# Decay attention: the exponents of four heads from one product

## The chip, the cores and the metric

The kernel runs on one core of one Trainium2 chip. The metric is the device time of one execution in microseconds (us). The engines are called PE (TensorE, the matrix products; PEld is its weight load), DVE (VectorE), ACT (ScalarE), POOL (GpSimd) and SP (SyncE, which here only issues DMAs).

## The reference, cut to what matters

Four stages follow one another on the same x of 2 × 1024 tokens and 128 features, each adding its result to x: differential attention, a mixture of experts, decay attention, and the experts again. Only the decay attention is touched:

```python
q = elu(x @ Wq) + 1;  k = elu(x @ Wk) + 1;  v = x @ Wv      # x layer-normed; 16 heads of 64
a = sigmoid(x @ Wa + ba + 2.0)                              # a decay for each token and head
# scan over the tokens, for each head:
S = a * S + k (outer) v;   z = a * z + k
out = (q . S) / (q . z + 1e-6)
x = x + out @ Wo
```

In chunks of 128 tokens the scan becomes products. With L, the running sum of log a within a chunk, the weight of key s for query n in one head is (k_s · q_n) · exp(L_n − L_s) for s ≤ n and 0 for others. What comes from earlier chunks is q · S, times exp(L_n).

## The kernel before, in words

`decay_attention` works on 16 chunks (`NT`; 8 to a sequence) of 128 tokens. It starts with a layer norm of its own (`layer_norm` with the tag d_ln): DVE finds mean and variance, normalises 16 tiles into XN (L94), PE transposes them and forms the logits of the decays (`decay_logits`, L1315, four tiles behind each quarter). In that block POOL runs `constants()`: it fills ones, triu, pick, LT, S, V1 and KTZ. At the end of the block all engines meet.

Then each engine runs its own queue over the chunks, in an order written out by hand and kept by semaphores. A chunk has four slots i = 0 to 3, each of four heads. In slot i PE runs `decays` for the next slot (products into LB, PSUM), `across_chunks` (q · S into OX), `within_chunk` (weights WB times V1 into OI) and `scores` (into AT) for the next slot. Between the slots it runs the projections, transposes, state products and the output product of neighbouring chunks.

The exponent of four heads goes through four engines. PE: `decays`, four bf16 products with pick (stationary, 128 × 128 for one head) and LT (moving, 128 columns), where LT has 48 rows that matter: L transposed, split in three bf16 parts. This puts L_n of one head in all 128 rows of LB. ACT: `exp_decay`, four activations of 128 columns, with the bias −L_s of the head from nlc, into DM. POOL: `mask`, zeros where s > n. DVE: `weigh`, AT times DM into WB.

Before the loop, L is found by a product with triu and split in three bf16 parts, Lp; PE transposes Lp for four chunks at a time into two PSUM banks (`LTP`), and ACT copies these to LT. POOL copies −L to nlc for two chunks, and then in `x_copy` for each later one.

Other steps that the prediction names: ACT's `exp_` (Relu into enegs, Exp into etmp) and DVE's `elu` form keys and queries; DVE's `combine` adds the two parts of the result, `reciprocals` (L1748, L1750) follows the last of a chunk, `update` keeps the state S, and POOL's `divide`, `keys_decayed` and `state_decayed` scale by the reciprocals and decays. DVE's order in a chunk (`step`) is

```python
combine(t, b, 1)
weigh(t, 2)
update(t, 0)
combine(t, b, 2)
weigh(t, 3)
if not last:
    elu_queries(n, nb)
combine(t, b, 3)
reciprocals(t, b)
if not last:
    weigh(n, 0)
```

Of the kernel before, what the change touches and what calls it, by code (L numbers as in the profile page):

```python
# [1219 lines left out]
def decay_attention(nc, X, ident, identb, weights):  # L1220

    NT, CPS, D, H, DH = 16, 8, 128, 16, 64
# [4 lines left out]
    with ExitStack() as ctx:  # L1227
        def sb(name, shape, dt=F32):
            return ctx.enter_context(nc.sbuf_tensor("d_" + name, shape, dt))
# [4 lines left out]
        XNT = sb("XNT", [P, NT * P])  # L1234
# [4 lines left out]
        LT = sb("LT", [P, NT, P], BF16)  # L1239
# [4 lines left out]
        la, L, nL, eL, wk, rem = (sb(n, [P, NT, H]) for n in ("la", "L", "nL", "eL", "wk", "rem"))  # L1244
# [3 lines left out]
        zz, mz, ez, lz = (sb(n, [P, NT, H]) for n in ("zz", "mz", "ez", "lz"))  # L1248
        Lp = sb("Lp", [P, NT, 3, H], BF16)
        Lr = sb("Lr", [P, NT, H])  # L1250
        xc = sb("xc", [P, 2, P])
        nlc = sb("nlc", [P, 2, H])
        etmp = sb("etmp", [P, 4, 512])
        enegs = sb("enegs", [P, 4, 512])
# [8 lines left out]
        O = sb("O", [P, 2, H, VW])  # L1263
        rd = sb("rd", [P, H])
# [3 lines left out]
        def psum(name, shape):  # L1268
# [8 lines left out]
                 "sd_done", "supd_done", "masked")  # L1277
# [3 lines left out]
         sd_done, supd_done, masked) = map(sem, names)  # L1281

        ZP, LP, TP = LB[:].rearrange("p h n -> p (h n)"), OI, OX
        LTP = (AT[0:3 * H].rearrange("p h n -> p (h n)"), SU[0:3 * H, :])
        (const_d, z_done, step_d, mz_ready, ez_ready, ez1_ready, lz_ready, la_ready, l_done, rem_ready, l_ready, e_ready,
         lp_ready, lt_done, lt_copied, nl_ready, nlc_ready, cut_ready) = map(
            sem, ("const", "z_done", "step", "mz_ready", "ez_ready", "ez1_ready", "lz_ready", "la_ready", "l_done",
                  "rem_ready", "l_ready", "e_ready", "lp_ready", "lt_done", "lt_copied", "nl_ready", "nlc_ready",
                  "cut_ready"))

        def constants():
            nc.gpsimd.memset(ones[:], 1.0).then_inc(const_d, 1)
            nc.gpsimd.memset(triu[:], 1.0).then_inc(const_d, 1)
            nc.gpsimd.memset(pick1[:], 0.0).then_inc(const_d, 1)
            nc.gpsimd.wait_ge(const_d, 3)

            nc.gpsimd.affine_select(out=triu[:], in_=triu[:], compare_op=ALU.is_ge, fill=0.0, base=0,
                                    pattern=[[1, P]], channel_multiplier=-1).then_inc(const_d, 1)
            for part in range(3):
                if part:  # L1300
                    nc.gpsimd.wait_ge(const_d, 4 + part)
# [3 lines left out]
            nc.gpsimd.wait_ge(const_d, 7)  # L1305
            nc.gpsimd.tensor_copy(pick[:], pick1[:].unsqueeze(2).to_broadcast([P, H, P])).then_inc(const_d, 1)
            nc.gpsimd.memset(LT[:].bitcast(U32), 0).then_inc(const_d, 1)
            nc.gpsimd.memset(S[:], 0.0).then_inc(const_d, 1)
            nc.gpsimd.memset(V1[:], 1.0).then_inc(const_d, 1)
            nc.gpsimd.memset(KTZ[:], 0.0).then_inc(const_d, 1)  # L1310
# [17 lines left out]
        with nc.Block() as block:  # L1328
            @block.tensor
            def _(pe):  # L1330
# [194 lines left out]
            def _(act):  # L1525
                def exp_(n, k, j):

                    act.wait_ge(proj_done, n * 6 + (j + 1))
                    if from_(n, 1):
                        act.wait_ge(elu_done, n * 4 + (k - 3))  # L1530
                    nc.scalar.activation(enegs[:, k], PA[:, j % 2], ACT.Relu, scale=-1.0).then_inc(neg_done, 1)
                    act.wait_ge(neg_done, n * 4 + (k + 1))
                    nc.scalar.activation(etmp[:, k], enegs[:, k], ACT.Exp, scale=-1.0).then_inc(exp_done, 1)
# [81 lines left out]
                act.wait_ge(nlc_ready, 2)  # L1615
# [9 lines left out]
            def _(pool):  # L1625
                def x_copy(n, b):
                    if from_(n, 2):

                        pool.wait_ge(proj_done, (n - 1) * 6)
                        pool.wait_ge(expd_done, (n - 1) * 4)  # L1630
                    nc.gpsimd.tensor_copy(xc[:, b], XNT[:, bass.ds(n * P, P)])
                    nc.gpsimd.tensor_copy(nlc[:, b], nL[:, bass.ds(n, 1), :].rearrange("p o h -> p (o h)"))\
                      .then_inc(xc_ready, 1)
# [70 lines left out]
            def _(dve):  # L1704
# [63 lines left out]
                def step(t, b, last=False):  # L1768
# [9 lines left out]
                    weigh(t, 2)  # L1778
                    update(t, 0)
# [29 lines left out]
                nc.vector.tensor_scalar_mul(nL[:], L[:], -1.0).then_inc(nl_ready, 1)  # L1809
# [5 lines left out]
                nc.vector.tensor_tensor(Lp[:, :, 2], Lr[:], Lp[:, :, 1], ALU.subtract).then_inc(lp_ready, 1)  # L1815
# [5 lines left out]
                dve.wait_ge(cut_ready, 4)  # L1821
                elu_queries(0, 0)
# [92 lines left out]
```

## Time and profile before

| | |
|---|---|
| time, median of 3 runs | 1272.67 us (1271.67 to 1273.79) |
| the profiled execution | 1272.21 us, its span 1270.2 us |
| busy over the span | PE 1062.8 us, DVE 760.0, ACT 743.9, POOL 452.3 |
| mean granted TensorE clock | 0.904 of full speed |
| decay attention, within the span | from 720.7 us (its layer norm) to 1102.4 us (the last sum), its loop from about 760 us |

Times in the rows below are microseconds from the start of the span. A timeline row gives start, duration, engine, line, operation, output<-inputs, shape and count, and in brackets how long the engine had been idle, and for what. Instructions of the same kind that follow one another are merged in one row. Matmul records are pipelined: the difference of two starts tells more than a duration.

### The profile page before, as it was taken

To read this page: it belongs to the slowest core of one execution; us is meant where nothing else is said; L and a number is where in the kernel's file an instruction comes from. 1 tells how busy PE (TensorE), PEld (TensorE's weight loads), DVE (VectorE), ACT (ScalarE), POOL (GpSimd) and SP (SyncE) were. 2 spreads that over 40 slices of the span, in tenths; PEclk is the share of its full clock that TensorE was granted. 3 is DMA by queue.
4 is the path that set the end of the run, shared out by engine and by line. 5 is a ranking of instruction groups with operands and counts; after the bars stand their busy time and mean duration, and the time that the engine had idled before them with its cause. 6 is when DMAs were issued, how large, how long until landed. Compare 5 with 4: busy or idle time off the path is not lost. (4 is left out here: it accounts for less than half of the span.)

```text
span 1270.2 us, 26889 instructions
## 1 busy us (share of the span) xinstructions
PE 1062.8 (84%) x10226; PEld 752.3 (59%) x10226; DVE 760.0 (60%) x1517; ACT 743.9 (59%) x1493; POOL 452.3 (36%) x597
## 2 busy tenths in 40 slices
PE   5269999999899886665999279999999999669994
PEld 3113333333333334565999157888888888559994
DVE  6288899888888835964333535555545454563333
ACT  5207888888888882222666265666666666216663
POOL 5202112112211223422676414343434343315762
PEclk9659999999999997756999679999999999859997
DMA  3510011011101006021111200000000000011114
GB/s 91 188 54 27 27 28 52 27 28 43 35 27 29 26 2 203 1 61 52 48 49 49 75 1 2 1 1 2 2 1 2 1 2 2 9 34 41 49 48 120
DMA packets 37821, 48.85 MB, mean 38 GB/s; under 512 B 9728, under 2 KB 20480, under 8 KB 37696
## 3 DMA queue, kind: packets, MB, share of 16 engines
q1 hardware_dynamic: 31552, 34.81, 9.1%
q0 software_dynamic: 4992, 10.23, 2.8%
q8 instruction: 84, 1.38, 0.4%
q10 hardware_dynamic: 1152, 2.10, 0.4%
q14 instruction: 41, 0.34, 0.1%
HBM read 32.13 MB, written 14.55 MB: 37 GB/s over the span
## 5 line engine op out<-in xcount | busy, mean ns | idle before, releaser
L551 ACT ACTIVATE PB<-S 128x512 f32<-128x512 f32 x576 | 310.2, 598 | 119.9 <-PE S L474 116.6
L592 DVE TENSOR_REDUCE mx<-S 128x2 f32<-128x1024 f32 (+1 forms) x192 | 207.3, 1127 | 21.1 <-PE S L460 21.0
L566 POOL TENSOR_SCALAR_AFFINE_SELECT PB<-PB 128x512 f32<-128x512 f32 x128 | 78.9, 634 | 362.5 <-ACT PB L551 362.5
L507 PE MATMUL PV<-PB,VP 128*32 128x256 f32 (+2 forms) x2560 | 180.7, 369 | 18.0 <-ACT OT L541 17.0
L1192 DVE TENSOR_TENSOR m_hs<-m_gs,m_UP 128x512 f32<-128x512 f32 x78 | 53.6, 687 | 157.9 <-ACT m_gs L1052 155.8
L460 PE MATMUL S<-W 48*128 48x512 bf16 (+3 forms) x640 | 97.6, 337 | 36.6 <-DVE mx L571 22.2
L474 PE MATMUL S<-W 50*128 50x512 bf16 (+3 forms) x768 | 121.8, 328 | 1.0
L507 PEld LDWEIGHTS PV<-PB,VP 128*32 128x32 f32 x2560 | 53.7, 108 | 87.1 <-issue 55.3
L913 POOL DMA_INDIRECT m_xs<-xn_rows,m_source x78 | 75.6, 970 | 81.3 <-DVE m_source L1167 58.1
L460 PEld LDWEIGHTS S<-W 48*128 48x128 bf16 x640 | 27.2, 96 | 127.6 <-issue 46.8
L1058 ACT ACTIVATE m_wgu<-W 128x1024 f32 x78 | 82.5, 1058 | 30.1 <-DVE m_etab L1172 28.9
L919 POOL DMA_INDIRECT yd_rows<-m_ys,m_target x78 | 76.8, 985 | 60.8 <-DVE m_ys L1199 60.8
L582 DVE TENSOR_REDUCE mx<-S 128x8 f32<-128x1024 f32 x64 | 78.3, 1223 | 21.5 <-PE S L453 20.7
L1568 ACT ACTIVATE d_DM<-d_LB,d_nlc 128x128 f32<-128x128 f32 x256 | 72.4, 367 | 24.8 <-PE d_LB L1397 24.3
L999 PE MATMUL m_GP<-m_xt,m_wgu 128*128 128x128 f32 x624 | 84.9, 280 | 1.8 <-ACT m_xt L1048 1.8
L1008 PE MATMUL m_YP<-W,m_hs 128*128 x624 | 82.8, 276 | 2.1 <-DVE m_ys L1199 1.2
L999 PE MATMUL m_UP<-m_xt,m_wgu 128*128 128x128 f32 x624 | 83.7, 278 | 0.0
L999 PEld LDWEIGHTS m_GP<-m_xt,m_wgu 128*128 128x128 f32 x624 | 77.7, 196 | 3.3 <-issue 3.3
L1638 POOL TENSOR_TENSOR d_gate<-ident 128x1 f32<-128x1 f32 x64 | 12.4, 193 | 188.7 <-ACT d_DM L1568 188.7
L1008 PEld LDWEIGHTS m_YP<-W,m_hs 128*128 128x128 f32 x624 | 75.8, 192 | 3.0 <-issue 3.0
L999 PEld LDWEIGHTS m_UP<-m_xt,m_wgu 128*128 128x128 f32 x624 | 77.4, 195 | 0.0
L1411 PE MATMUL d_AT<-d_QT,d_KTZ 128*128 128x128 f32 x512 | 71.6, 283 | 0.0
(260 smaller groups left out, 2065.1 us busy)
## 6 DMA issues: line engine op xcount, KB each, us to landing
W<-qk_parts SPq DMA_DIRECT2D x224, 32.0 KB
qk_parts<-OT SPq DMA_DIRECT2D x24, 256.0 KB
W<-qk_parts SPq DMA_DIRECT2D x32, 96.0 KB
W<-qk_parts SPq DMA_DIRECT2D x32, 64.0 KB
W<-in_L_ffn_w_gate SPq DMA_DIRECT2D x1, 2048.0 KB, 9.1
W<-in_L_ffn_w_up SPq DMA_DIRECT2D x1, 2048.0 KB, 15.4
xn_rows<-m_XN SPq DMA_DIRECT2D x8, 256.0 KB, 2.3
m_GB<-yd_rows SPq DMA_DIRECT2D x8, 256.0 KB, 5.6
```

The source lines that it names most:

```text
L460: ins = nc.tensor.matmul(S1[:, b, a, 256 * k:256 * k + w], QS[base:base + KR, s, h, qb * P:(qb + 1) * P], KS[base:base + KR, s, h, c * 512 ...
L474: ins = nc.tensor.matmul(S2[:, j % 3, col:end], KS[base:base + KM, s, h, kb * P:(kb + 1) * P], QS[base:base + KM, s, h, q0:q0 + end - col] ...
L507: ins = nc.tensor.matmul(PV[32 * u:32 * u + 32, shift + col:shift + end], VP[:, g, kb, u // 2, :], PB[:, slot, col:end], start=(kb == 0 an ...
L551: nc.scalar.activation(PB[:, j % NPB, :], S2[:, j % 3, :], ACT.Exp, scale=SC).then_inc(exp_done, 1)
L566: nc.gpsimd.affine_select(out=tri, in_=tri, compare_op=ALU.is_ge, fill=0.0, base=0, pattern=[[0, U], [1, P]], channel_multiplier=-1).then_ ...
L582: nc.vector.reduce_max(mx[:, g % 2, 2].rearrange("p a h q -> p (a h) q")[:, :, q:q + 2], S1[:, b].rearrange("p a (h j k) -> p (a h) j k", ...
L592: nc.vector.reduce_max(mx[:, g % 2, c, :, heads[0], qb], S1[:, b, :, 0:w], AX.X)\
L913: pool.indirect_dma_start(out=xs[:, s % XB], out_offset=None, in_=XD[:, :], in_offset=bass.IndirectOffsetOnAxis(ap=source[:, s:s + 1], axi ...
L919: pool.indirect_dma_start(out=YD[:, :], out_offset=bass.IndirectOffsetOnAxis(ap=target[:, s:s + 1], axis=0), in_=ys[:, s % 2], in_offset=N ...
L999: last = nc.tensor.matmul(H[:, s % 2, j * P:(j + 1) * P], wgu[:, s % 2, k, j * P:(j + 1) * P], xt[:, s % 2], start=True, stop=True)
L1008: last = nc.tensor.matmul(YP[:, 0:P], hs[:, s % 2, j * P:(j + 1) * P], WD[:, bass.ds(e, 1), j, :].rearrange("p o d -> p (o d)"), start=(j ...
L1058: nc.scalar.activation(wgu[:, s % 2], W3[:, 0:2 * n].rearrange("p (k e f) -> p k e f", k=2, e=E) [:, :, bass.ds(e, 1), :].rearrange("p k o ...
```

## The change

PE now forms the whole exponent L_n − L_s for four heads in one product. The stationary operand is NLT[0:112] of the chunk: rows 0 to 63 are ones, rows 64 to 111 the three parts of −L, transposed. The moving operand is LQ, 112 rows × 512 columns for a slot: rows 0 to 47 hold LT times the selector pick, so that the ones pick up L_n of the right head; rows 64 to 111 hold the selector itself, so that it picks −L_s. ACT then needs one activation of 512 columns without a bias.

For this DVE forms LQ for each chunk (`queries_decay`, 48 × 2048 bf16, two chunks ahead, two before the loop), Lp gets seven slots of 16 columns (three parts, zeros, three negated parts), the transposes give 112 rows, and ACT copies each PSUM bank twice, to LT and to NLT. POOL's constants get three more selects, two fills of LQ and ones in NLT, and lose the zeros in LT. The nlc copies go. Buffers for the start are laid over O, and enegs has two parts instead of four.

```diff
-        LT = sb("LT", [P, NT, P], BF16)
+        LT = sb("LT", [3 * H, NT, P], BF16)
+        NLT = sb("NLT", [P, NT, P], BF16)
+        LQ = sb("LQ", [P, 2, H, P], BF16)
...
-        Lp = sb("Lp", [P, NT, 3, H], BF16)
+        Lp = sb("Lp", [P, NT, 7, H], BF16)
...
-            for part in range(3):
-                if part:
-                    nc.gpsimd.wait_ge(const_d, 4 + part)
+            for m, part in enumerate((0, 1, 2, 4, 5, 6)):
+                if m:
+                    nc.gpsimd.wait_ge(const_d, 4 + m)
                 nc.gpsimd.affine_select(out=pick1[:], in_=pick1[:], compare_op=ALU.not_equal, fill=1.0,
                                         base=-H * part, pattern=[[-1, H]],
                                         channel_multiplier=1).then_inc(const_d, 1)
...
             nc.gpsimd.tensor_copy(pick[:], pick1[:].unsqueeze(2).to_broadcast([P, H, P])).then_inc(const_d, 1)
-            nc.gpsimd.memset(LT[:].bitcast(U32), 0).then_inc(const_d, 1)
+            nc.gpsimd.wait_ge(const_d, 11)
+            for b in range(2):
+                nc.gpsimd.tensor_copy(LQ[:, b], pick[:]).then_inc(const_d, 1)
+            nc.gpsimd.memset(NLT[0:64], 1.0).then_inc(const_d, 1)
             nc.gpsimd.memset(S[:], 0.0).then_inc(const_d, 1)
...
                     if i or from_(t, 1):
                         pe.wait_ge(expd_done, t * 4 + i)
-                    for j in range(4):
-                        last = nc.tensor.matmul(LB[:, j], pick[:, 4 * i + j],
-                                                LT[:, bass.ds(t, 1), :].rearrange("p o n -> p (o n)"),
-                                                start=True, stop=True)
-                    last.then_inc(lb_done, 1)
+                    if i == 0:
+                        pe.wait_ge(lq_ready, t + 1)
+                    nc.tensor.matmul(LB[:].rearrange("p h n -> p (h n)"), NLT[0:7 * H, t],
+                                     LQ[0:7 * H, b, 4 * i:4 * i + 4].rearrange("p h n -> p (h n)"),
+                                     start=True, stop=True).then_inc(lb_done, 1)
...
+                    if n * 4 + k >= 2:
+                        act.wait_ge(exp_done, n * 4 + k - 1)
+                    nc.scalar.activation(enegs[:, k % 2], PA[:, j % 2], ACT.Relu, scale=-1.0).then_inc(neg_done, 1)
...
-                    for j in range(4):
-                        h = 4 * i + j
-                        last = nc.scalar.activation(DM[:, i % 2, j], LB[:, j], ACT.Exp, bias=nlc[:, b, h:h + 1])
-                    last.then_inc(expd_done, 1)
+                    nc.scalar.activation(DM[:, i % 2], LB[:], ACT.Exp).then_inc(expd_done, 1)
...
-                    nc.scalar.activation(LT[0:3 * H, 4 * q:4 * q + 4].rearrange("p t n -> p (t n)"), LTP[q % 2], ACT.Copy)\
-                      .then_inc(lt_copied, 1)
+                    nc.scalar.activation(LT[:, 4 * q:4 * q + 4].rearrange("p t n -> p (t n)"), LTP[q % 2][0:3 * H], ACT.Copy)
+                    nc.scalar.activation(NLT[4 * H:7 * H, 4 * q:4 * q + 4].rearrange("p t n -> p (t n)"),
+                                         LTP[q % 2][4 * H:7 * H], ACT.Copy).then_inc(lt_copied, 1)
...
+                def queries_decay(n, b):
+                    if n >= 2:
+                        dve.wait_ge(lb_done, (n - 1) * 4)
+                    nc.vector.tensor_tensor(LQ[0:3 * H, b], LT[:, n].unsqueeze(1).to_broadcast([3 * H, H, P]),
+                                            pick[0:3 * H], ALU.mult).then_inc(lq_ready, 1)
...
                     weigh(t, 2)
+                    if t + 2 < NT:
+                        queries_decay(t + 2, b)
                     update(t, 0)
...
-                nc.vector.tensor_tensor(Lp[:, :, 2], Lr[:], Lp[:, :, 1], ALU.subtract).then_inc(lp_ready, 1)
+                nc.vector.memset(Lp[:, :, 3], 0.0)
+                chain.link(nc.vector.tensor_tensor(Lp[:, :, 2], Lr[:], Lp[:, :, 1], ALU.subtract))
+                nc.vector.tensor_scalar_mul(Lp[:, :, 4:7], Lp[:, :, 0:3], -1.0).then_inc(lp_ready, 1)
                 dve.wait_ge(e_ready, 4)
...
                 dve.wait_ge(cut_ready, 4)
+                dve.wait_ge(lt_copied, NT // 4)
+                queries_decay(0, 0)
+                queries_decay(1, 1)
                 elu_queries(0, 0)
```

## Rows read from the trace of the kernel before

**Rows 1.** Busy us of each engine (instructions) by stretch, granted clock, DMA.
```profile
760.00:781.00 21.00, 20.15 (x156) 17.30 (x154) 8.96 (x17) 13.51 (x34) 7.39 (x13) 0.92 0.00 1
...
884.00:905.00 21.00, 20.61 (x184) 17.72 (x182) 10.88 (x23) 13.27 (x33) 9.28 (x14) 1.00 0.01 2
```
**Rows 2.** Groups by line and shape, 760 to 1092: busy us, mean ns, idle before.
```profile
L1568 ACT ACTIVATE d_DM<-d_LB,d_nlc 128x128 f32<-128x128 f32 x256 | 72.4, 367 | 24.8 <-PE d_LB L1397 24.3 <-issue 0.5
...
L1533 ACT ACTIVATE d_etmp<-d_enegs 128x512 f32<-128x512 f32 x60 | 37.8, 630 | 1.9
```
**Rows 3.** Timeline of PE, slot 1 of a steady chunk.
```profile
914.22 0.59 PE L1333 MATMUL d_PA<-d_WK,d_xc 128*128 128x512 f32 x1
...
914.65 0.39 PE L1397 MATMUL d_LB<-d_LT,d_pick 128*128 128x128 bf16 x4
...
914.87 0.67 PE L1423 MATMUL d_OX<-d_S,d_QT 128*128 128x130 f32 x4
...
915.04 0.50 PE L1423 MATMUL d_OX<-d_S,d_QT 128*128 128x130 f32 x3
...
915.37 1.00 PE L1431 MATMUL d_OI<-d_V,d_WB 128*128 128x65 f32 x8
```
**Rows 4.** Timeline of all engines, between two chunks.
```profile
908.68 0.63 POOL L1640 TENSOR_SCALAR_AFFINE_SELECT d_DM<-d_DM 128x512 f32<-128x512 f32 x1
908.99 0.35 DVE L1748 TENSOR_SCALAR d_rd<-d_O 128x16 f32<-128x16 f32 x1
...
909.54 0.63 DVE L1730 TENSOR_TENSOR d_WB<-d_AT,d_DM 128x512 f32<-128x512 f32 x1
...
910.23 0.19 PEld L1431 LDWEIGHTS d_OI<-d_V,d_WB 128*128 128x128 f32 x1
```
**Rows 5.** Line 1748: duration ns least, median, most; first and last start.
```profile
L1748 DVE TENSOR_SCALAR d_rd<-d_O x16: 174/356/359, 781.6 to 1093.3; 128x16 f32<-128x16 f32 x16
```
**Rows 6.** Timeline of the stage's layer norm: POOL, DVE and PE.
```profile
722.04 0.54 POOL L1302 TENSOR_SCALAR_AFFINE_SELECT d_pick<-d_pick 128x16 f32<-128x16 f32 x2 [0.46 <-POOL d_pick L1302]
722.65 1.89 POOL L1306 CAST d_pick<-d_pick 128x2048 bf16<-128x2048 f32 x1
...
728.07 3.65 POOL L1310 MEMSET d_KTZ<- 128x4096 f32 x1
...
728.19 3.67 DVE L94 TENSOR_SCALAR d_etmp<-X,d_ln_mv,d_ln_rstd 128x128 f32<-128x128 f32 x2
...
735.85 1.73 PE L1315 MATMUL d_LB<-d_WA,d_XNT 128*128 128x16 f32 x8
...
742.05 0.52 POOL L1687 COPY d_xc<-d_XNT 128x128 f32<-128x128 f32 x2 [10.33 <-SPq L1328]
```
**Rows 7.** Groups of DVE by line and shape, whole span.
```profile
L1160 DVE TENSOR_TENSOR m_place_oh<-m_lane_no,m_placeb 128x1024 bf16<-128x1024 bf16 x8 | 5.0, 683 | 0.0
...
L94 DVE TENSOR_SCALAR a_XN<-X,lna_mv,lna_rstd 128x128 f32<-128x128 f32 x16 | 4.2, 342 | 0.0
...
L1154 DVE TENSOR_TENSOR m_marks<-m_slot_no,m_slotb 128x1248 bf16<-128x1248 bf16 x2 | 1.6, 807 | 0.1
```
**Rows 8.** Timeline of the loop's start: ACT and PE.
```profile
757.68 0.57 ACT L1612 ACTIVATE d_LT<-d_AT 48x512 bf16<-48x512 f32 x1
...
759.25 0.58 ACT L1612 ACTIVATE d_LT<-d_SU 48x512 bf16<-48x512 f32 x1
...
760.11 1.77 PE L1411 MATMUL d_AT<-d_QT,d_KTZ 128*128 128x128 f32 x8
```
**Rows 9.** Timeline of PE and DVE, slots 2 and 3 of a chunk.
```profile
905.95 1.00 PE L1431 MATMUL d_OI<-d_V,d_WB 128*128 128x65 f32 x8
...
920.66 0.39 PE L1397 MATMUL d_LB<-d_LT,d_pick 128*128 128x128 bf16 x4
...
922.43 0.43 DVE L1737 TENSOR_TENSOR d_ox<-d_OX,d_eL 128x260 f32<-128x260 f32 x1 [2.66 <-PE d_OI L1431]
...
927.17 1.00 PE L1431 MATMUL d_OI<-d_V,d_WB 128*128 128x65 f32 x8
```

More of the change, by code:

```diff
@@ L1242, in decay_attention @@
         ones = sb("ones", [P, P])
-        la, L, nL, eL, wk, rem = (sb(n, [P, NT, H]) for n in ("la", "L", "nL", "eL", "wk", "rem"))
+        la, L, eL, wk = (sb(n, [P, NT, H]) for n in ("la", "L", "eL", "wk"))
         dec = sb("dec", [P, NT, HP])
@@ L1247, in decay_attention @@
         V1 = sb("V1", [P, 2, H, VW])
-        zz, mz, ez, lz = (sb(n, [P, NT, H]) for n in ("zz", "mz", "ez", "lz"))
-        Lp = sb("Lp", [P, NT, 3, H], BF16)
-        Lr = sb("Lr", [P, NT, H])
+        Lp = sb("Lp", [P, NT, 7, H], BF16)
         xc = sb("xc", [P, 2, P])
-        nlc = sb("nlc", [P, 2, H])
         etmp = sb("etmp", [P, 4, 512])
-        enegs = sb("enegs", [P, 4, 512])
+        enegs = sb("enegs", [P, 2, 512])
         Kn = sb("Kn", [P, 2, H * DH])
@@ L1263, in decay_attention @@
         O = sb("O", [P, 2, H, VW])
+        zz, mz, ez, lz, rem, Lr = (O[:].rearrange("p b h v -> p (b h v)")[:, m * NT * H:(m + 1) * NT * H]
+                                   .rearrange("p (t h) -> p t h", h=H) for m in range(6))
         rd = sb("rd", [P, H])
@@ L1276, in decay_attention @@
                  "ox_ready", "comb_done", "rd_step", "rd_ready", "yn_done", "wo_done", "x_added", "su_done", "ks_done",
-                 "sd_done", "supd_done", "masked")
+                 "sd_done", "supd_done", "masked", "lq_ready")
         (xc_ready, proj_done, elu_done, v_done, exp_done, yt_done, yt_copied, kt_done,
@@ L1280, in decay_attention @@
          ox_ready, comb_done, rd_step, rd_ready, yn_done, wo_done, x_added, su_done, ks_done,
-         sd_done, supd_done, masked) = map(sem, names)
+         sd_done, supd_done, masked, lq_ready) = map(sem, names)
         ZP, LP, TP = LB[:].rearrange("p h n -> p (h n)"), OI, OX
-        LTP = (AT[0:3 * H].rearrange("p h n -> p (h n)"), SU[0:3 * H, :])
+        LTP = (AT[0:7 * H].rearrange("p h n -> p (h n)"), SU[0:7 * H, :])
         (const_d, z_done, step_d, mz_ready, ez_ready, ez1_ready, lz_ready, la_ready, l_done, rem_ready, l_ready, e_ready,
-         lp_ready, lt_done, lt_copied, nl_ready, nlc_ready, cut_ready) = map(
+         lp_ready, lt_done, lt_copied, cut_ready) = map(
             sem, ("const", "z_done", "step", "mz_ready", "ez_ready", "ez1_ready", "lz_ready", "la_ready", "l_done",
-                  "rem_ready", "l_ready", "e_ready", "lp_ready", "lt_done", "lt_copied", "nl_ready", "nlc_ready",
-                  "cut_ready"))
+                  "rem_ready", "l_ready", "e_ready", "lp_ready", "lt_done", "lt_copied", "cut_ready"))
         def constants():
@@ L1304, in constants @@
                                         channel_multiplier=1).then_inc(const_d, 1)
-            nc.gpsimd.wait_ge(const_d, 7)
+            nc.gpsimd.wait_ge(const_d, 10)
             nc.gpsimd.tensor_copy(pick[:], pick1[:].unsqueeze(2).to_broadcast([P, H, P])).then_inc(const_d, 1)
-            nc.gpsimd.memset(LT[:].bitcast(U32), 0).then_inc(const_d, 1)
+            nc.gpsimd.wait_ge(const_d, 11)
+            for b in range(2):
+                nc.gpsimd.tensor_copy(LQ[:, b], pick[:]).then_inc(const_d, 1)
+            nc.gpsimd.memset(NLT[0:64], 1.0).then_inc(const_d, 1)
             nc.gpsimd.memset(S[:], 0.0).then_inc(const_d, 1)
@@ L1530, in exp_ @@
                         act.wait_ge(elu_done, n * 4 + (k - 3))
-                    nc.scalar.activation(enegs[:, k], PA[:, j % 2], ACT.Relu, scale=-1.0).then_inc(neg_done, 1)
+                    if n * 4 + k >= 2:
+                        act.wait_ge(exp_done, n * 4 + k - 1)
+                    nc.scalar.activation(enegs[:, k % 2], PA[:, j % 2], ACT.Relu, scale=-1.0).then_inc(neg_done, 1)
                     act.wait_ge(neg_done, n * 4 + (k + 1))
-                    nc.scalar.activation(etmp[:, k], enegs[:, k], ACT.Exp, scale=-1.0).then_inc(exp_done, 1)
+                    nc.scalar.activation(etmp[:, k], enegs[:, k % 2], ACT.Exp, scale=-1.0).then_inc(exp_done, 1)
                 def v_copy(n, b, c):
@@ L1630, in x_copy @@
                         pool.wait_ge(expd_done, (n - 1) * 4)
-                    nc.gpsimd.tensor_copy(xc[:, b], XNT[:, bass.ds(n * P, P)])
-                    nc.gpsimd.tensor_copy(nlc[:, b], nL[:, bass.ds(n, 1), :].rearrange("p o h -> p (o h)"))\
-                      .then_inc(xc_ready, 1)
+                    nc.gpsimd.tensor_copy(xc[:, b], XNT[:, bass.ds(n * P, P)]).then_inc(xc_ready, 1)
                 def mask(t, i):
@@ L1687, in _ @@
                     nc.gpsimd.tensor_copy(xc[:, n], XNT[:, n * P:(n + 1) * P]).then_inc(xc_ready, 1)
-                pool.wait_ge(nl_ready, 1)
-                for n in range(2):
-                    nc.gpsimd.tensor_copy(nlc[:, n], nL[:, n, :]).then_inc(nlc_ready, 1)
                 pool.wait_ge(cut_ready, 4)
@@ L1808, in _ @@
                                         L[:].rearrange("p t h -> p (t h)"), ALU.subtract).then_inc(rem_ready, 1)
-                nc.vector.tensor_scalar_mul(nL[:], L[:], -1.0).then_inc(nl_ready, 1)
                 elu_keys(0, 0)
```

1 line of the change is left out of this document (removed).

## The prediction

> **What bounds the kernel now.** First the busy time by stretches: in the decay loop PE is busy for 20.61 of 21 us, ACT for 13.27 and DVE for 10.88 [rows 1]. The exponents are thus not the bound, though the 256 of them take ACT 72.4 us [rows 2]; a shorter ACT can't shorten the loop by itself.
>
> Next PE's instructions in one slot of a steady chunk [rows 3]. Four products of 128 columns pass in 914.87 − 914.65 = 0.22 us, 0.056 each. Behind them the first step of the across-chunk group lasts 915.04 − 914.87 = 0.17, the other three (915.37 − 915.04)/3 = 0.11. I read the difference as a weight load that could not hide behind so short a product: 0.055 us is lost in each slot.
>
> Then the one place where PE is not the bound, the within-chunk product of slot 0 [rows 4]. Its weight load starts at 910.23, right behind weigh on DVE (909.54 + 0.63 = 910.17). There DVE's chain (elu, combine, reciprocals, weigh) is as long as PE's own work, and PE loses up to 0.08 us: the load's 0.19 less the 0.11 of a step of the product ahead, beside which it could run. In the chain `reciprocals` at L1748 takes 0.35 us while POOL masks (908.68 to 909.31). Its shortest is 0.174, in the last chunk, where POOL idles [rows 5].
>
> Last the two starts of the stage, which no loop hides. In its layer norm a pair of normalisations on DVE that started at 728.19 ended at 731.86, with POOL's KTZ fill (728.07 to 731.72) [rows 6], while the first layer norm of the kernel took 0.342 for each [rows 7]. So DVE stands while POOL fills. (By the Trainium skill, GPSIMD Engine Reference, Specifications, GpSimd's SBUF interfaces are shared with VectorE, and contend with VectorE instructions in a two-port mode or with two SBUF inputs. The trace agrees: 3.67 us.) And the loop's first scores start at 760.11, behind the four copies to LT [rows 8].
>
> **The change, part by part.** The profiled execution took 1272.21 us, 0.46 below the median of 1272.67; the sum is made against it.
>
> *1. POOL's constants, which DVE waits for.* Three more selects on pick1 cost about 1.0 us (two passed in 0.54, and each waits for the one before). The two fills of LQ copy 2048 elements each; the nearest row, the cast to pick with as many, took 1.89: 3.8 us. NLT's fill has 2048 bf16 elements, at the pace of KTZ's (3.65 for 4096) 1.8; LT's, of 1024 words, is dropped, 0.9. Together 5.7, so the KTZ fill ends at 737.4 instead of 731.7 [rows 6]. POOL has cover for it: it idled 10.33 us ahead of 742.05. DVE has none. At each end of a POOL instruction two normalisations got through, like the pair above; with ends at about 727.5, 729.4, 731.1, 732.0, 733.8 and 737.4, twelve of sixteen are done only then. The third quarter's transposes on PE end at 738.0 instead of 735.85, and all that PE did from there until the block ended still lies ahead: **+2.3 us** with the last quarter's small delay. Bounds: 0, if copies are quick or DVE gets in between; 5.7, if nothing gets in before KTZ's end. I take 2.3, as the trace shows two at an end.
>
> *2. The start of the loop.* ACT makes eight copies of 48 × 512 instead of four, one every 0.49 us from 757.68 on (759.25 was the fourth, behind a wait): the last ends at 757.68 + 7 × 0.49 + 0.58 = 761.69 [rows 8]. Only then DVE forms LQ for chunks 0 and 1, and `elu_queries(0, 0)` stands behind both. The trace has no such product. All-bf16 ones took 0.683 for 1024 elements and 0.807 for 1248 [rows 7], 0.00055 an element: 1.25 for 2048, 1.17 where one follows another. Bounds: 1.17, and 2.5, four times the 512-element product of 0.63 [rows 4]. So LQ(0) is there at 762.97, LQ(1) at 764.14, the first elu of the queries some 0.65 later, and the first scores start at 764.80 instead of 760.11 [rows 8]: **+4.7 us**, and +7.2 at 2.5 a product. What follows in chunk 0 hangs on these scores. (The Trainium skill, VectorE: DVE Perf Modes, the perf-mode tier table, gives 1.224 for such a product of 2048; by it the start would cost 4.65.) The granted clock is 0.92 over 760 to 781 [rows 1], so PE spends (1 − 0.92) × 21 × 2 = 3.4 us of it at the lower level, 1.2 GHz, after it stood idle ahead of 760; that costs up to 1.7 us. With a longer idle ahead, the low stretch may miss that work or last again as long: −1.7 to +1.7, and I take 0.
>
> Costed at nothing: the longer split of L on DVE (a small fill and a negation of 768 elements, 0.5 us at most) is hidden, as ACT comes to the copies only at 757.68, behind its other work. With that cover gone it costs 0.5. The dropped nlc copies free POOL, which idles. The new wait on exp_done in ACT is for work two places ahead on ACT itself.
>
> *3. The loop, PE.* One product of 512 columns streams as many columns as four of 128: 0.215, half of the f32 step of L1333, which streams twice (914.65 − 914.22 = 0.43) [rows 3]. It saves 0.01, and behind it the weight load is hidden, 0.11 instead of 0.17. That makes 0.06 a slot. Slots 1 and 2 issue theirs in PE's own stretch: 0.12 a chunk. The other two products lie beside DVE's chain, and pay only if that chain shortens.
>
> *4. The loop, DVE's chain.* One exponent of 512 columns without bias takes ACT about 0.6 (0.630 for L1533's of that size) instead of 72.4/64 = 1.13 [rows 2]. So the mask that now runs from 908.68 to 909.31 ends at 908.79, and L1748 at 908.99 meets an idle POOL: 0.17 instead of 0.35 [rows 4, 5]. The chain is 0.18 shorter, PE's own way 0.12, and most of the loss of 0.08 goes: 0.18 a chunk. Parts 3 and 4 give 0.30 a chunk, 4.2 us in fourteen chunks and 0.4 in the first two: **−4.6 us**. Bounds: −2.0 if the chain stays as long, −5.2 if every slot pays in full.
>
> *5. The loop, DVE's new product.* `queries_decay` waits until the chunk's fourth product is done, about 921.05 (920.66 + 0.39). Behind it in DVE's queue stand update, combine of slot 2 and weigh of slot 3; DVE idled 2.66 us ahead of that combine, at 922.43 [rows 9]. LQ is then written until 922.3, update until 923.2, combine until 924.1 (two parts each, like the 0.43 of that row), and weigh until 924.8, or 925.6 with waits between them. PE takes that weigh at 927.17, so 1.6 us of cover are left, and 0.3 if the product takes 2.5: nothing. Beyond that cover each 0.1 us would cost 1.4 us in fourteen chunks.
>
> Sum: 1272.2 + 2.3 + 4.7 − 4.6 = 1274.6 us; set on the median 1275.1. I forecast **1274.8**.
>
> **The rivals.** *A, as summed*, with an own range of 1273.2 to 1276.4: chance 0.52.
>
> *B, DVE's chain stays as long*: L1748 meets other POOL work, or weigh comes late. The loop gives back 2.0: 1277.2. For it, two paths of equal length meet at slot 0; against it, the 0.174 of rows 5. Chance 0.18.
>
> *C, the start costs more*: LQ's products go at the pace of the 0.63 row (+2.5), or the low clock covers chunk 0 twice (+1.7): 1276.3 to 1277.1. Against it: rows 7 are of the same types. Chance 0.08.
>
> *D, the constants stay covered*: the layer norm ends as before, 1272.3. For it: no copy from bf16 to bf16 is in the trace, and it may be quicker than the cast. Chance 0.14.
>
> *E, faster, by the merged product itself*: if it cost PE next to nothing, a slot would save 0.22 + 0.055 = 0.28; slots 1 and 2 give 0.56 and the other two, with the chain, 0.18 + 0.08 a chunk, 12.3 us in fifteen: 1266.9. It decides from about 0.23 a slot on, where 15 × (0.46 + 0.18) passes 7.0 + 2.5. Against it: at 0.056 for 128 columns the old products leave little but the columns, which stay [rows 3]. Chance 0.08. The Trainium skill (TensorE: Matmul & The Clock Gate, Back-to-back issue gap) puts the spacing in a stream of loads and products at about 81 ns for 128 columns and 131 for 512. By that, an estimate, a slot saves 4 × 81 − 131 = 193 ns and the 55 behind it, the loop 10 us, and the time would be 1269; the 56 ns here speak against its first figure.
>
> **How the numbers follow.** 0.2%, 2.5 us, is about what a measurement of this kernel can tell from no change. A lies around +2.4, on both sides of that: 0.30 same, 0.22 slower. B and C are slower (0.26); D is same (0.12) or just faster (0.02); E is faster. So faster 0.10, same 0.42, slower 0.48. The range leaves out E and the upper ends of B and C: 1272.0 to 1278.0.
>
> **What would show it.** The KTZ fill ends near 737.4, and the copies that stood at 742.05 start some 2.3 us later; else part 1 is wrong. The first scores come 4.7 us later against those. Steps of 0.11 behind the product of 512 columns; L1748 near 0.17; from the within-chunk product of slot 3 to the next one 20.9 us instead of 927.17 − 905.95 = 21.22 [rows 9]. About 21.1 there means B, under 20.6 E. If PE waits for weigh in slot 3, part 5 is wrong and the forecast too low.

## The result, and the profile after

The changed kernel took 1283.58 us (1281.62 to 1285.9) against 1272.59 us before: ratio 1.0083, 95% interval [1.0068, 1.0098], 11.0 us slower. The forecast was 1274.8, 2.1 us slower, which by the prediction's own 2.5 us can't be told from no change, with a range to 1278.0. Slower it was, but by five times as much.

The profiled execution of after lasted 14.4 us longer than that of before. Four events cut both into stretches: GpSimd's first fill of the decay stage, its first copy of the layer norm's result, the first scores, the last weighing. Before has the first and the last of them (timeline of POOL and DVE; the second row is the sixteen normalisations, the rest is in [rows 6, 8]) at:

```profile
720.66 0.20 POOL L1292 MEMSET d_ones<- 128x128 f32 x1 [13.97 <-SPq L50]
726.93 8.01 DVE L94 TENSOR_SCALAR d_etmp<-X,d_ln_mv,d_ln_rstd 128x128 f32<-128x128 f32 x16
1090.47 0.69 DVE L1730 TENSOR_TENSOR d_WB<-d_AT,d_DM 128x512 f32<-128x512 f32 x1
```

The same timeline of after, from the first fill to the first copy, with PE's transposes at L113:

```profile
725.12 0.20 POOL L1294 MEMSET d_ones<- 128x128 f32 x1 [13.87 <-SPq L50]
...
730.10 3.73 POOL L1311 COPY d_LQ<-d_pick 128x2048 bf16<-128x2048 bf16 x2
...
730.63 14.54 DVE L94 TENSOR_SCALAR d_etmp<-X,d_ln_mv,d_ln_rstd 128x128 f32<-128x128 f32 x16
733.77 1.80 POOL L1312 MEMSET d_NLT<- 64x2048 bf16 x1
...
738.19 3.50 POOL L1315 MEMSET d_KTZ<- 128x4096 f32 x1
...
741.83 1.81 PE L113 MATMUL d_PA<-ident,d_etmp 128*128 128x128 f32 x7 [9.23 <-DVE d_etmp L94]
...
752.22 0.53 POOL L1689 COPY d_xc<-d_XNT 128x128 f32<-128x128 f32 x2 [10.53 <-SPq L1333]
```

and of after's start of the loop (PE's products for the values stand ahead of it) and its last weighing:

```profile
758.87 3.61 PE L1338 MATMUL d_PA<-d_WV,d_xc 128*128 128x512 f32 x4 [1.57 <-DVE d_Kn L1707]
...
768.96 0.57 ACT L1616 ACTIVATE d_LT<-d_AT 48x512 bf16<-48x512 f32 x1
...
773.20 0.59 ACT L1617 ACTIVATE d_NLT<-d_SU 48x512 bf16<-48x512 f32 x1
...
773.90 2.35 DVE L1735 TENSOR_TENSOR d_LQ<-d_LT,d_pick 48x2048 bf16<-48x2048 bf16 x2 [9.53 <-ACT d_NLT L1617]
...
775.26 0.59 PE L1403 MATMUL d_LB<-d_LQ,d_NLT 112*128 112x512 bf16 x1 [3.43 <-DVE d_LQ L1735]
...
776.18 1.27 DVE L1707 SCALAR_TENSOR_TENSOR d_QT<-d_PA,d_etmp 128x512 f32<-128x512 f32 x2
...
777.00 2.05 PE L1416 MATMUL d_AT<-d_QT,d_KTZ 128*128 128x128 f32 x8 [1.15 <-DVE d_QT L1707]
...
1103.86 0.69 DVE L1729 TENSOR_TENSOR d_WB<-d_AT,d_DM 128x512 f32<-128x512 f32 x1
```

Differences of these starts, in us, with a second execution of the changed kernel that was profiled among the experiments (its spans are worked out in the same way):

| stretch | before | after | after, again |
|---|---|---|---|
| span's start to the stage's first fill | 720.66 | 725.12 | 720.29 |
| first fill to first copy (layer norm) | 21.39 | 27.10 | 27.08 |
| first copy to first scores | 18.06 | 24.78 | 23.77 |
| first scores to last weighing (loop) | 330.36 | 326.86 | 329.76 |
| last weighing to the end | 179.75 | 180.74 | 180.84 |
| span | 1270.22 | 1284.60 | 1281.75 |

The first line is no part of the change: no line ahead of the stage was touched, and the second execution reaches it 0.37 us earlier than before. Over all profiles of this study it lay between 718.6 and 725.1. Without it the change costs 14.38 − 4.46 = 9.9 us in the first profile and 11.53 + 0.37 = 11.9 us in the second, around the 11.0 of the medians. It is lost in the layer norm (5.7), at the start of the loop (6.7 and 5.7) and behind the loop (1.0), and the loop gives back 3.5 and 0.6.

The steady loop itself did what it should. PE's timeline in after: the merged product, the across-chunk group behind it, and the within-chunk product of slot 3 in two chunks; then the row of the reciprocals' first instruction over 830 to 1070 (ns least, median, most; first and last start):

```profile
894.62 0.38 PE L1403 MATMUL d_LB<-d_LQ,d_NLT 112*128 112x512 bf16 x1
894.84 0.61 PE L1428 MATMUL d_OX<-d_S,d_QT 128*128 128x130 f32 x4
895.29 0.89 PE L1436 MATMUL d_OI<-d_V,d_WB 128*128 128x65 f32 x7
...
921.95 1.00 PE L1436 MATMUL d_OI<-d_V,d_WB 128*128 128x65 f32 x8
...
942.88 1.00 PE L1436 MATMUL d_OI<-d_V,d_WB 128*128 128x65 f32 x8
```
```profile
L1754 DVE TENSOR_SCALAR d_rd<-d_O x11: 174/174/176, 841.3 to 1050.6; 128x16 f32<-128x16 f32 x11
```

A chunk takes 942.88 − 921.95 = 20.93 us, 0.29 less than [rows 9]. The merged product passes in 0.22, as the four did; behind it the across-chunk group takes 0.45 instead of the 0.50 of [rows 3]. The reciprocals' first instruction takes 174 ns, as in the last chunk of before [rows 5].

Part of what the loop gained was spent again on TensorE's clock. Windows of ten us (busy us of PE, PEld, DVE, ACT, POOL; granted clock; DMA), of before and of the second execution of after, each from ten us behind the first copy on:

```profile
752.00:762.00 10.00, 5.58 (x49) 4.76 (x49) 1.51 (x6) 8.77 (x20) 3.33 (x4) 0.92 0.00 0
762.00:772.00 10.00, 10.00 (x71) 7.64 (x70) 5.67 (x11) 5.08 (x13) 4.26 (x7) 0.91 0.01 2
```
```profile
757.00:767.00 10.00, 3.80 (x37) 3.19 (x35) 0.22 (x5) 9.70 (x20) 2.91 (x2) 0.96 0.00 0
767.00:777.00 10.00, 6.45 (x27) 5.84 (x28) 5.09 (x7) 2.11 (x4) 2.57 (x5) 0.50 0.00 0
777.00:787.00 10.00, 10.00 (x63) 6.98 (x62) 4.53 (x8) 4.51 (x8) 2.79 (x4) 0.85 0.01 2
...
797.00:807.00 10.00, 10.00 (x75) 7.62 (x74) 5.14 (x10) 3.50 (x7) 4.42 (x5) 0.83 0.02 3
```

In the second execution of after ScalarE makes the eight copies from 763.1 to 767.9. PE works 3.80 of the ten us of the first window, and the next ten us run wholly at 0.50, the lower level of 1.2 GHz. In the first profile it came at the same place: the decay product at 775.26 above takes 0.59 where the one in the loop takes 0.38. In before the clock averages 0.92 and 0.91 over the same place. A second low stretch, in the last of these windows, came in the second of the two executions alone; why stays open.

This accounts for the two different loops. Taken over windows of one us in the 40 us behind the first scores, PE worked 3.4 us at the lower level in before, 6.0 in after and 12.2 in the second execution (its busy time times (1 − clock) × 2). At half the clock half of that time is lost, by estimate; without it the loops of the table take 328.7, 323.9 and 323.7 us, and both profiles of after give back 4.8 to 5.0.

### The profile page after: what moved, and what is told of

Its sections match the earlier page's. It is cut to its first block and busy times, and to the rows that moved or that the text cites. A ratio compares the mean times of both kernels' runs of the same rounds, so it can differ in the third digit from the quotient of the medians.

```text
span 1284.6 us, 26344 instructions
## 1 busy us (share of the span) xinstructions
PE 1067.2 (83%) x10034; PEld 750.8 (58%) x10034; DVE 780.2 (61%) x1534; ACT 712.0 (55%) x1305; POOL 458.4 (36%) x586
## 5 line engine op out<-in xcount | busy, mean ns | idle before, releaser
L1048 ACT ACTIVATE m_xt<-m_XT 128x128 f32<-128x128 f32 x78 | 21.7, 278 | 85.8 <-PE m_XT L990 85.7
```

## The experiments

Theory T1: the loss lies in the three places of the table, each with its own cause (GpSimd's fills; the order at the start; the low clock behind PE's idle time), and the loop's gain is real. The rivals stand in the expectations. All edits are to the changed kernel. First it was run again, unchanged:

> The changed kernel, not edited, as the base of the others and for a second profile of it. T1 (the loss lies where the first profile of it shows it: +5.7 us in the layer norm that runs beside GpSimd's fills, +6.7 us from there to the first scores, -4.5 us in the loop): 1283 us, layer-norm loss and start as in the first profile, and the 4.46 us by which that profile was already late at the stage's layer norm shrink or vanish, as no line ahead of it was changed. R1 (the 4.46 us belong to the change, by where its buffers lie or by the clock that the stage before leaves): they stay at 4 us or more.

1284.66 us, ratio to before 1.0088 [1.0069, 1.0108]; the table holds its profile. T1 holds for the layer norm and the start (5.7 each), and 4.46 became −0.37, so R1 falls. Of the loop's −4.5 only −0.6 came, with the longer time at the lower clock.

**Fills off GpSimd.**

```
-            for b in range(2):
-                nc.gpsimd.tensor_copy(LQ[:, b], pick[:]).then_inc(const_d, 1)
-            nc.gpsimd.memset(NLT[0:64], 1.0).then_inc(const_d, 1)
+        (behind the sixteen normalisations, on VectorE)
+            dve.wait_ge(const_d, 11)
+            for b in range(2):
+                nc.vector.tensor_copy(LQ[:, b], pick[:])
+            nc.vector.memset(NLT[0:64], 1.0)
```

> Only the two fills of the queries' decay operand and the ones of the negated logs are taken from GpSimd and put on VectorE behind its sixteen normalisations, where it is idle while the transposes end. T1 (no normalisation gets through while GpSimd runs fills back to back): GpSimd's list ends 9.2 us earlier, the sixteen normalisations span about 8 us instead of 14.5, the first copies of the layer norm's result come 5.3 to 5.7 us earlier; 1277.6 to 1278.4 us. R2 (the layer norm was late because of the low TensorE clock or of the run, not of the fills): the span of the normalisations stays near 14 us and the time within 1 us of the changed kernel's.

1274.34 us, 1.0016 [0.9995, 1.0038]. Its timeline of the layer norm:

```profile
720.16 0.20 POOL L1298 MEMSET d_ones<- 128x128 f32 x1 [13.92 <-SPq L50]
...
724.62 3.14 DVE L89 TENSOR_SCALAR d_ln_ve<-d_ln_mv 128x16 f32<-128x16 f32 x1
...
727.68 3.53 POOL L1315 MEMSET d_KTZ<- 128x4096 f32 x1
...
728.33 6.61 DVE L94 TENSOR_SCALAR d_etmp<-X,d_ln_mv,d_ln_rstd 128x128 f32<-128x128 f32 x16
734.86 1.28 DVE L1327 COPY d_LQ<-d_pick 128x2048 bf16<-128x2048 bf16 x2
...
741.96 0.52 POOL L1696 COPY d_xc<-d_XNT 128x128 f32<-128x128 f32 x2 [10.75 <-SPq L1340]
```

First fill to first copy: 741.96 − 720.16 = 21.80 us, against 27.1 with the fills on GpSimd and 21.39 before. T1 holds, with 5.3 us, and R2 falls. The profiled execution is shorter by as much (1278.55 against 1283.79 us). The median fell by 10 us, below the expected 1277.6; the two intervals leave room for 5, and where the rest comes from stays open.

**Gaps between the fills.** GpSimd keeps them all, and waits for the end of each (`nc.gpsimd.wait_ge(const_d, 12 + b)` and so on, five waits).

> GpSimd keeps all its fills, but waits for the end of each before it issues the next. T1 in its strong form (VectorE gets in only where GpSimd stops between two instructions): one or two normalisations get through at each of the five ends, the 9.8 us wait splits into waits of one fill each (3.7, 3.7, 1.8, 1.0, 1.8, 3.5), and since ten of sixteen are then done ahead of the last fill, the layer norm ends 1 to 3 us earlier than in the changed kernel: 1280.5 to 1282.5 us. R3 (a normalisation stands for as long as any fill of GpSimd runs, gap or none, because it needs longer than the gap): 1283 to 1285 us, and again two normalisations at most before the last fill ends.

1282.0 us, 1.0061 [1.0040, 1.0082]. The first three normalisations in after, and the first eight here, by the timeline of DVE in a window that ends ahead of KTZ's end or start:

```profile
730.63 11.21 DVE L94 TENSOR_SCALAR d_etmp<-X,d_ln_mv,d_ln_rstd 128x128 f32<-128x128 f32 x3
```
```profile
727.90 8.29 DVE L94 TENSOR_SCALAR d_etmp<-X,d_ln_mv,d_ln_rstd 128x128 f32<-128x128 f32 x8
...
736.10 3.54 POOL L1319 MEMSET d_KTZ<- 128x4096 f32 x1
```

In after the second and third normalisations end only at 730.63 + 11.21 = 741.84, with KTZ's fill (738.19 + 3.50). With gaps eight are through at 736.19, as KTZ's fill begins (the expectation said ten). First fill to first copy takes 24.5 us, 2.6 less than in after. So in after one normalisation got past the five borders between fills issued back to back, and here one or two got past each place where GpSimd stopped. R3 falls.

**Early start.** VectorE forms the first queries first, then both decay operands after the first pair of copies; TensorE's first decay product goes ahead of the first scores.

```
-                dve.wait_ge(lt_copied, NT // 4)
+                elu_queries(0, 0)
+                dve.wait_ge(lt_copied, 1)
                 queries_decay(0, 0)
                 queries_decay(1, 1)
-                elu_queries(0, 0)
...
-                pe.wait_ge(lt_copied, NT // 4)
                 decays(0, 0, 0)
+                pe.wait_ge(lt_copied, NT // 4 - 1)
                 scores(0, 0, 0)
```

> Only the order at the start of the loop is changed: VectorE forms the first queries ahead of the two decay operands, the operands wait for the first pair of the eight copies alone (they read chunks 0 and 1), TensorE's first decay product goes ahead of the first scores, and these wait for six of the eight copies, which free their bank. T1 (+6.7 us at the start is made of the copies' longer chain and of both operands standing between copies and queries): the first scores start about 4.4 us earlier and the first weighing 3.5 to 4 us earlier behind the layer norm; 1279.6 to 1280.2 us. R4 (the start is bound by the low clock of TensorE in chunk 0, or by the copies alone): 1282 us or more.

1277.43 us, 1.0017 [1.0000, 1.0034]. The first copy stood at 749.98; the timeline of its start:

```profile
767.23 2.35 DVE L1735 TENSOR_TENSOR d_LQ<-d_LT,d_pick 48x2048 bf16<-48x2048 bf16 x2 [0.39 <-ACT d_NLT L1617]
...
769.69 2.08 PE L1416 MATMUL d_AT<-d_QT,d_KTZ 128*128 128x128 f32 x8 [0.57 <-ACT d_NLT L1617]
```

First scores 769.69 − 749.98 = 19.7 us behind the copy, 4.1 and 5.1 earlier than in the two profiles of after. T1 holds for the start; R4 falls. The median fell by 7 us, below the expected 1279.6. From there to the last weighing it takes 327.4, between the two profiles of after.

**TensorE kept busy.** 27 products of 512 bf16 columns that nobody reads, into the bank LB, where TensorE waits for the copies.

```
                     last.then_inc(lt_done, 1)
+                    for j in range((0, 10, 3, 14)[q]):
+                        nc.tensor.matmul(LB[:].rearrange("p h n -> p (h n)"), identb[:],
+                                         pick[:, 0:4].rearrange("p h n -> p (h n)"), start=True, stop=True)
```

> The changed kernel with 27 products of 512 bf16 columns, which nobody reads, in the places where TensorE waits for the eight copies: 10 behind the second group of LT products, 3 behind the third, 14 behind the last. Nothing of the result changes. T1 for the 10 to 14 us at half the clock that all profiles of the changed kernel show from 18 to 20 us behind the layer norm on, and that of before shows for 3.4 us alone (it follows TensorE's idle stretch ahead of the first decay product): that stretch shrinks to 3.4 us or goes, the first weighing comes within 1 us of where it was, and chunks 0 and 1 are 1.5 to 3 us shorter; 1280.5 to 1282.5 us. R7 (the half clock there has another cause): the stretch stays and the time too, or grows by the products' own time, 1284 us or more.

1278.5 us, 1.0034 [1.0018, 1.0049]. Its windows, from the same place as those of after, and the last output product behind the loop, in the first profile of after and here:

```profile
757.00:767.00 10.00, 7.58 (x56) 4.80 (x56) 0.31 (x5) 9.70 (x20) 2.91 (x2) 1.00 0.00 0
767.00:777.00 10.00, 8.04 (x45) 5.19 (x44) 5.79 (x8) 3.01 (x6) 2.57 (x5) 1.00 0.00 0
777.00:787.00 10.00, 9.61 (x82) 8.13 (x82) 6.19 (x11) 5.75 (x11) 4.84 (x7) 1.00 0.01 2
```
```profile
1112.28 3.75 PE L1394 MATMUL d_SU<-d_WO,d_YTS 128*128 128x128 f32 x16 [0.73 <-issue]
```
```profile
1103.74 2.02 PE L1394 MATMUL d_SU<-d_WO,d_YTS 128*128 128x128 f32 x16 [0.73 <-issue]
```

The low stretch is gone. The first scores come when they came (23.8 us behind the copy), and from them to the last weighing it takes 324.47 us: 5.3 less than the second profile of after, 5.9 less than before, of which fifteen chunks at 0.30 make 4.5, and before's own 3.4 us at the lower level most of the rest. R7 falls. The end behind the last weighing fell too, to 178.6 us from 180.8, which T1 did not foresee and which brings the time below the expected 1280.5. Most of this is the clock as well: the last output product ran at the upper level, 2.02 us, against 3.75 in both profiles of after, and ended 10.1 us behind the last weighing instead of 12.2 and 12.3. Why the clock fell later there stays open.

**The loop's parts.** Three runs undo one part each, and one adds work: four exponents of 128 columns without bias; the same with a bias (a column of zeros); four products of 128 columns; and half of `queries_decay`'s product done a second time, from chunk 2 on, ahead of it.

```
-                    nc.scalar.activation(DM[:, i % 2], LB[:], ACT.Exp).then_inc(expd_done, 1)
+                    for j in range(4):
+                        last = nc.scalar.activation(DM[:, i % 2, j], LB[:, j], ACT.Exp)
+                    last.then_inc(expd_done, 1)
```
```
+                        last = nc.scalar.activation(DM[:, i % 2, j], LB[:, j], ACT.Exp, bias=zb[:, 0:1])
```
```
+                        last = nc.tensor.matmul(LB[:, j], NLT[0:7 * H, t], LQ[0:7 * H, b, 4 * i + j],
+                                                start=True, stop=True)
```
```
+                        nc.vector.tensor_tensor(LQX[:], LT[:, n].unsqueeze(1).to_broadcast([3 * H, 8, P]),
+                                                pick[0:3 * H, 0:8], ALU.mult)
```

> The product of 512 columns stays, but its exponents are taken by four instructions of 128 columns, still without bias. T1 (the loop's 0.30 us a chunk come from two sources: about 0.12 from the single product, about 0.18 from ScalarE and VectorE's chain, which the single exponential shortens): the chunk period rises from 20.93 to about 21.1 us, the instruction that starts the reciprocals takes 356 ns again instead of 174 ns; 1286 to 1287 us. R5 (the whole of it comes from the product): 20.93 us and no change. R6 (the whole of it from the exponential): 21.2 us, 1288 us.

> The product of 512 columns stays; its exponents are taken by four instructions of 128 columns, each with a bias, which here is a column of zeros: the form that the kernel before has. T2 (formed after the run with four exponents without bias moved nothing: what shortens the chain is that the bias is gone, 0.157 us from one to the next instead of 0.25, and not that four became one): the group takes 1.1 us again, the mask ends some 0.3 us later, the reciprocals' first instruction stands at 356 ns in place of 174 ns, the chunk period is 21.02 to 21.12 us, 1.3 to 2.7 us over the loop; 1286 us. R6 (neither the bias nor the number of exponents matters to the loop): 20.93 us.

> The single exponential stays, but the exponents come from four products of 128 columns with the same 112 stationary rows, one to a head. T1: the chunk period rises by about 0.12 us to 21.05 us, as the four take 0.22 us as one does and the first of the work behind them loses 0.055 us at each of the places where it is on the path; the reciprocals' first instruction stays at 174 ns; about 1285 us. R5 (the whole loop gain comes from the product): 21.2 us. R6: 20.93 us.

> The product that forms a chunk's decay operand on VectorE is done one and a half times: half of it once more, ahead of it, into a buffer that nobody reads, some 0.6 us a chunk. T1 (1.6 us of VectorE's cover are left there, as the prediction says): chunk period 20.93 us, time as the changed kernel. R9 (the operand is on the path, or next to it): the period grows by up to 0.6 us, 8 us in all.

In this order: 1285.25 us, 1.0077 [1.0052, 1.0103]; 1287.28, 1.0107 [1.0080, 1.0134]; 1287.37, 1.0103 [1.0082, 1.0125]; 1282.82, 1.0079 [1.0051, 1.0107]. The medians can't tell these apart; the rows of the reciprocals' first instruction can, over 830 to 1070, with the exponents' group (830 to 1050: busy, mean ns, idle before) of the first two:

```profile
L1756 DVE TENSOR_SCALAR d_rd<-d_O x11: 175/175/176, 841.0 to 1050.3; 128x16 f32<-128x16 f32 x11
...
L1574 ACT ACTIVATE d_DM<-d_LB 128x128 f32<-128x128 f32 x168 | 32.4, 280 | 17.7 <-PE d_LB L1403 17.7
```
```profile
L1757 DVE TENSOR_SCALAR d_rd<-d_O x11: 353/355/358, 839.0 to 1050.1; 128x16 f32<-128x16 f32 x11
...
L1575 ACT ACTIVATE d_DM<-d_LB,d_zb 128x128 f32<-128x128 f32 x168 | 47.5, 366 | 14.2 <-PE d_LB L1404 14.2
```
```profile
L1755 DVE TENSOR_SCALAR d_rd<-d_O x11: 174/174/176, 839.2 to 1050.6; 128x16 f32<-128x16 f32 x11
```
```profile
L1758 DVE TENSOR_SCALAR d_rd<-d_O x12: 174/174/175, 834.7 to 1064.9; 128x16 f32<-128x16 f32 x12
```

The chunk period is (last − first start) over the intervals: 20.93 us with four exponents, 21.11 with a bias to each, 21.14 with four products, 20.93 with the longer operand. That four exponents became one is worth nothing to the loop; T1 missed there. Without a bias four take 32.4/42 = 0.77 us a slot, with one 1.13, as in [rows 2], and then VectorE's instruction stands at 355 ns again. The single product is worth 0.21, more than the expected 0.12, which fits the 0.05 of the first across-chunk step at each of the four slots, slots 0 and 3 too now that the chain is short. The two undone singly cost 0.18 + 0.21 and give 0.30 together, as would be if at slot 0 either one covered part of the other; no run undoes both. R5 and R6 both fall, and R9.

**Versions that put the edits together.** `best`: fills on VectorE, early start, and the NLT copies on VectorE beside ScalarE's LT copies. `best2`: fills, early start and 15 of the products that nobody reads (10, 3, 2). `best3`: as `best2`, with KTZ's zeros on ScalarE ahead of the square root, and the fills of S and V1 on VectorE:

```
+            nc.scalar.activation(KTZ[:].rearrange("p b k h q -> p (b k h q)")[:, 0:2048],
+                                 X[:].rearrange("p t d -> p (t d)"), ACT.Copy, scale=0.0)
...
+            nc.vector.memset(S[:], 0.0)
+            nc.vector.memset(V1[:], 1.0)
```

> Three edits together: the fills behind the normalisations on VectorE, the early start with queries formed first and both operands after the first copies, and the four copies of the negated logs on VectorE beside ScalarE's four. T1: layer norm 1.5 us shorter than in the kernel before (6.6 against 8.0 us of normalisations), first weighing 19 to 20.5 us behind it (20.35 in the kernel before), loop 4.3 us shorter than before, 1 us lost behind the loop: 1267 to 1270 us, so faster than both. R8 (the half clock in chunk 0 comes all the same): 1270 to 1273 us.

> Fills behind the normalisations on VectorE, early start, and 15 products that nobody reads in the places where TensorE waits for the copies (10, 3 and 2). If the three gains of their own runs stand beside each other (7.6 us of layer norm, 4 us of start, 3 to 4 us from the full clock in chunks 0 and 1 and behind the loop): 1267 to 1270 us, faster than the kernel before by 4 to 6 us. If the early start has taken what the products would give, since it leaves TensorE less idle: 1271 to 1273 us, no difference from before.

> As the one before it in this call, and the last three fills leave GpSimd too: the zeros of the keys are written by ScalarE ahead of the square root (a copy with scale 0), the zeros of the state and the ones of the values by VectorE behind its normalisations. If the wait for GpSimd is all that made the sixteen normalisations longer than 16 times 0.26 us: they span 4.2 to 4.5 us instead of 6.6, and the time is 2 to 2.4 us below that of the other kernel; 1265 to 1268 us. If ScalarE's zeros come too late for the square root, or VectorE's fills for the end of the block: 0 to 2 us above it.

`best`: 1273.7 us, 0.9990 [0.9974, 1.0006], no difference from before and short of the expected 1267 to 1270: the low clock came all the same (R8; 0.50 from 764 to 773), and the layer norm took 22.8 us, as `L89` at 725.31 stood for 6.59 us behind the fills. `best2`: 1272.53, 0.9981 [0.9964, 0.9997], the second of its two expectations: the three gains don't add. By the ratios the edits singly took 9, 9 and 7 us off the changed kernel, and together (with 15 products instead of 27) 14. `best3`: 1266.91, 0.9940 [0.9917, 0.9962], as expected, the fastest of all, faster than before by 8.3 us (5 to 11); below `best2` by 5.6 instead of 2 to 2.4, as L89's wait (3.13 us there) went too. Its layer norm:

```profile
723.21 0.20 POOL L1298 MEMSET d_ones<- 128x128 f32 x1 [13.94 <-SPq L50]
723.23 1.91 ACT L1315 ACTIVATE d_KTZ<-X 128x2048 f32<-128x2048 f32 x1 [2.51 <-PEq L1901]
...
727.67 0.48 DVE L89 TENSOR_SCALAR d_ln_ve<-d_ln_mv 128x16 f32<-128x16 f32 x1
...
728.77 4.19 DVE L94 TENSOR_SCALAR d_etmp<-X,d_ln_mv,d_ln_rstd 128x128 f32<-128x128 f32 x16
...
739.92 0.53 POOL L1704 COPY d_xc<-d_XNT 128x128 f32<-128x128 f32 x2 [11.80 <-SPq L1345]
```

739.92 − 723.21 = 16.7 us, 4.7 less than the kernel before. With GpSimd out of the way L89 waits no more (0.48), and the normalisations follow at 0.26 us.

## Why the prediction was wrong, point by point

**1. POOL's constants: this step failed.** It says "At each end of a POOL instruction two normalisations got through, like the pair above; [...] twelve of sixteen are done only then", and takes 2.3 us between bounds of 0 and 5.7. The length of GpSimd's list was right: KTZ's fill was to end at 737.4 and ended at 741.69 − 4.46 = 737.2. But one normalisation was done by 732.1 and none more until KTZ's end. The term was the upper bound, 5.7. The gaps run shows the step's rule at work where GpSimd stops between its fills, with one or two at a stop; where it doesn't, one border of two fills let one through and the next four none. The pair in [rows 6] ended with KTZ's fill, so it says nothing of a passage between two fills. Before does hold one passage: the first two normalisations went through between V1's fill and KTZ's. Its timeline of DVE up to 728:

```profile
726.93 1.34 DVE L94 TENSOR_SCALAR d_etmp<-X,d_ln_mv,d_ln_rstd 128x128 f32<-128x128 f32 x2
```

They end at 728.3, while KTZ's fill starts at 728.07 [rows 6]. Why that border let two pass and the four in after none stays open. (By the Trainium skill, GPSIMD Engine Reference, Specifications, the two engines share SBUF interfaces. The trace agrees; that VectorE is the one to stand, through a whole run of fills, is what this trace shows, with the 9.23 us of idle PE ahead of its transposes at 741.83.)

**2. The start of the loop: the term was mis-sized.** It says "+4.7 us"; measured 6.7 and 5.7. In both profiles of after the first scores come 8.0 us behind the first copy to LT, against 2.43 in [rows 8]: 5.6 instead of 4.7. Of the missing 0.9, 0.8 is the copies' spacing: seven intervals took 773.20 − 768.96 = 4.24, 0.61 each, where LT and NLT alternate, not 0.49. The operand product was right: 2.35 for two, 1.17 each. The rest of the 6.7 is 1.1 us by which the first copy to LT itself came later in the first profile (16.74 us behind the first copy of the layer norm's result instead of 15.63). That is the clock again: the four products for the values ran at the lower level, 3.61 us at 758.87, where they take 1.98 in before and in the second profile.

**The low clock: set at 0, and it was not.** The prediction gave −1.7 to +1.7 for one stretch of 3.4 us that might "last again as long". In the second profile of after it lasts for the whole ten us of a window and part of the next, and a second one follows. From first scores to last weighing the kernel kept busy needs 324.47, the two profiles of after 326.86 and 329.76: 2.4 and 5.3 us. Set against before, which had its own 3.4 us, the term measured +1.0 and +3.9 (4.5 of the steady chunks less 3.5 and 0.6). The idle of PE that the longer start brings is what costs; filled with work, the low stretch doesn't come.

**3 and 4. The loop: right in size.** −4.6 predicted; the steady chunk gives 21.23 − 20.93 = 0.30, 4.5 in fifteen. L1748 did meet an idle POOL. The cause of part 4 was put on one exponent "of 512 columns without bias"; the runs give it to the missing bias alone.

**5. The new product on DVE: right.** Half as much again changed nothing.

**Behind the loop** 1.0 us more was not foreseen. The last output product ends 12.2 and 12.3 us behind the last weighing, and 11.6 in before, where part of it still ran at the upper level (3.55 us instead of 3.75); the transposes ahead of it had slowed too. That is 0.6 to 0.7 of the 1.0; the rest stays open.

**The sum**, without what lay ahead of the stage: 5.7 + 6.7 − 3.5 + 1.0 = 9.9 and 5.7 + 5.7 − 0.6 + 1.1 = 11.9, against 2.3 + 4.7 − 4.6 = 2.4. Of the rivals, B's and E's mechanisms didn't occur (L1748 at 174 ns; the merged product at 0.22 us), nor D's; C named the low clock and priced it at 1.7. None had constants at their upper bound, which lay in the text.

## What to carry to other kernels

Where an engine's wait has been seen once, at one end, the bound for a longer run of the same work is the whole run, unless the trace shows a passage in its middle. Idle-time cover has to be asked of each engine that the moved work can hold up, not of the engine that does it: the same fills that cost 5.7 us on GpSimd cost 0.4 on VectorE behind its last normalisation. A setup that lengthens a stretch in which TensorE waits is paid a second time in the granted clock behind it, and this kernel got that back by giving TensorE something to do there.

## What the runs showed of the hardware

- Fifteen of sixteen normalisations, which follow at 0.26 us when free, waited until GpSimd's last fill had ended, 9.8 us for the first of them; with a stop between the fills, one or two passed at a stop. The same held L89, 128 × 16 elements, for 6.59 us where it takes 0.48.
- ScalarE's exponent of 128 columns starts every 0.25 us with a bias per partition and every 0.16 us without one; one of 512 takes 0.59.
- A bf16 product of 512 columns passes in 0.22 us, as four of 128 do, so that merging saves only the 0.05 behind it.
- 27 products that nobody reads, some 6 us of TensorE's work (27 × 0.22), made the kernel faster: 1278.5 against 1284.66 us, 1.0034 against 1.0088 of before.
